# Loading a block of rows earlier and multiplying it later, and spreading layer 3 over 14 chunks for two tiles at a time

## The diff under test

Six things are changed together. (1) At the start, k1's five transfers are issued before those of k0 and of the later ids, quad 0's first half is loaded in three parts that the pair steps wait for one by one, and ScalarE issues its load after its last copy of k1. (2) k2 and the small weights are loaded after quad 1's diagonal. (3) The store and the load of quad n+3 are issued ahead of the diagonal of quad n+1. (4) A quad's `first` and `pair` steps stand later: `first` by 14 chunks, the four pairs by 10, 9, 7 and 6. (5) Layer 3 runs for two tiles at once (256 columns, except the last two tiles), in 14 parts from chunk 29 after the party's end. (6) ScalarE takes 4 chunks instead of 5 in blocks 2, 4, 6 and 8, and the second gram stands two chunks later.

The hunks on buffers, on the declarations of semaphores and on the numbering of tiles as parties in waits are left out.

```diff
 TB = P // BB
-TILES = BLOCKS // TB
+PARTIES = [*((first, 2 * TB) for first in range(0, BLOCKS - 2 * TB, 2 * TB)),
+           (BLOCKS - 2 * TB, TB), (BLOCKS - TB, TB)]
+ENDS = [first + size for first, size in PARTIES]
+PARTY = max(size for first, size in PARTIES)
+PARTY_OF_BLOCK = [i for i, (first, size) in enumerate(PARTIES) for k in range(size)]
 MC = QC // P
...
 PAIRS = ((0, 2), (2, 4), (4, 6), (6, 7))
+HALF_PARTS = (0, 2, 4, 7)
 NA = [5] * BLOCKS
+NA[2:10:2] = [4] * 4
 NA[BLOCKS - 2:] = [6, 7]
...
 AHEAD = [CHUNKS - n for n in ND]
-AHEAD[0:6] = 7, 6, 6, 6, 6, 6
+AHEAD[0] += 2
+for _b in range(1, 6):
+    AHEAD[_b] += 1
 LATE_SUMS = 5
...
 SLOTS = slots()
-GATHERS_AT = [min((QUADS - 2) * EACH, 3 + i // 2 + min(i // 10, EACH - 3)) for i in range(len(A_LIST) + 1)]
-FRONT = {"first": (-38,), "pair": (-30, -22, -13, -4), "layer1": (1, 3, 5, 7, 8, 10, 11), "scalars": (17,),
+_times = [b + a / NA[b] for b, a in A_LIST] + [BLOCKS]
+GATHERS_AT = [min((QUADS - 2) * EACH, 3 + int(_t * EACH / JB) + min(int(_t / 2), EACH - 3)) for _t in _times]
+FRONT = {"first": (-24,), "pair": (-20, -13, -6, 2), "layer1": (1, 3, 5, 7, 8, 10, 11), "scalars": (17,),
          "ec": (17,), "x1_high": (12,), "x1_low": (13,), "z1": (14,)}
...
               "ec": (-3,), "x1_high": (12,), "x1_low": (13,), "z1": (14,)}
-FRONT_OF_4 = {**FRONT, "first": (-17,), "pair": (-15, -11, -7, -2)}
-FRONT_OF_5 = {**FRONT, "first": (-26,), "pair": (-24, -18, -11, -4)}
+FRONT_OF_4 = {**FRONT, "first": (-17,), "pair": (-15, -11, -6, 2)}
 FRONT_OF_HALF = {"first": ((0, 5),), "pair": ((0, 6), (0, 7), (0, 8), (0, 9)),
...
               "ec": ((2, 1),), "x1_high": ((2, 10),), "x1_low": ((3, 0),), "z1": ((3, 2),)}
-FRONTS = {2: FRONT_OF_2, 3: FRONT_OF_3, 4: FRONT_OF_4, 5: FRONT_OF_5}
+FRONTS = {2: FRONT_OF_2, 3: FRONT_OF_3, 4: FRONT_OF_4}
 GB = 2
...
 GRAM_PLACES = [(GB * n + 3, 7) for n in range(GRAMS - 1)]
-GRAM_PLACES[0:2] = (4, 6), (6, 7)
+GRAM_PLACES[0:2] = (4, 6), (6, 9)
 GRAM_AT = {at: n for n, at in enumerate(GRAM_PLACES)}
-L3_AT = {(2, 1): 0, (2, 2): 1, (2, 3): 2, (2, 4): 3, (2, 5): 4}
-Z_AT = (2, 6)
+L3_FROM, L3_PARTS = 29, 14
+Z_AFTER = L3_FROM + L3_PARTS
+def chunks_after(b, u):
+    ended = sum(end <= b for end in ENDS[:-1])
+    return ended - 1, (b - ENDS[ended - 1] + 1) * CHUNKS + u if ended else -1
 def place(name, i, v):
...
                     sp.wait_ge(l1_step, GROUPS * (UNIT_OF_QUAD[n - 2] + 1))
-                if v != 0:
+                if v == 0:
+                    for first, end, landed in zip(HALF_PARTS, HALF_PARTS[1:], half_in):
+                        load_rows(sp, v, first, end, landed)
+                else:
                     load_rows(sp, v, FIRST, FIRST + 1, first_in[lane(v, 2)])
-                load_rows(sp, v, 0, GROUPS, groups_in[lane(v, 2)])
+                    load_rows(sp, v, 0, GROUPS, groups_in[lane(v, 2)])
             def place_diagonal(n):
...
             sp.dma_start(base_sb[:], base.rearrange("p (k g) -> p k g", g=EACH)).then_inc(ids_first_in, 16)
-            sp.dma_start(ids_all[:, 1:QUADS, :], ids_of[:, 1:QUADS, :]).then_inc(ids_in, 16)
-            sp.dma_start(k0s[:], k0_first).then_inc(k0_in, 16)
-            sp.dma_start(k0b[:], k0_second).then_inc(k0_in, 16)
             for part in range(K1_PARTS):
...
                 sp.dma_start(k1_raw[:, cols], k1_t[:, cols]).then_inc(k1_in[part], 16)
+            sp.dma_start(k0s[:], k0_first).then_inc(k0_in, 16)
+            sp.dma_start(k0b[:], k0_second).then_inc(k0_in, 16)
+            sp.dma_start(ids_all[:, 1:QUADS, :], ids_of[:, 1:QUADS, :]).then_inc(ids_in, 16)
             store(0)
...
             place_diagonal(0)
-            sp.dma_start(k2[:], k2_t).then_inc(k2_in, 16)
-            sp.dma_start(w3s[:], w3).then_inc(late_in, 16)
-            sp.dma_start(b1s[:], b1).then_inc(late_in, 16)
-            sp.dma_start(b2s[:], b2).then_inc(late_in, 16)
-            store(3)
+            store(UNIT_OF_QUAD[2])
+            load(UNIT_OF_QUAD[2])
             for n in range(QUADS):
-                if n + 2 < QUADS:
-                    load(UNIT_OF_QUAD[n + 2])
+                if n + 3 < QUADS:
+                    store(UNIT_OF_QUAD[n + 3])
+                    load(UNIT_OF_QUAD[n + 3])
                 if n + 1 < QUADS:
                     place_diagonal(n + 1)
-                if n + 3 < QUADS:
-                    store(UNIT_OF_QUAD[n + 3])
+                if n == 1:
+                    sp.dma_start(k2[:], k2_t).then_inc(k2_in, 16)
+                    sp.dma_start(w3s[:], w3).then_inc(late_in, 16)
+                    sp.dma_start(b1s[:], b1).then_inc(late_in, 16)
+                    sp.dma_start(b2s[:], b2).then_inc(late_in, 16)
             sp.wait_ge(l1_step, GROUPS * (len(UNITS) - 1))
...
                 ins.then_inc(g_done, 1)
-            def layer3(t, part):
-                if part == 0:
-                    pe.wait_ge(g_out, (t + 1) * TB // GB)
-                    at = GRAM_PLACES[(t + 1) * TB // GB - 1] if t < TILES - 1 else (BLOCKS, 0)
+            def layer3(i, first_field, end_field):
+                samples = PARTIES[i][1] * BB
+                if first_field == 0:
+                    pe.wait_ge(g_out, ENDS[i] // GB)
+                    at = GRAM_PLACES[ENDS[i] // GB - 1] if ENDS[i] < BLOCKS else (BLOCKS, 0)
                     pe.wait_ge(ec_ready, 1 + sum(at >= place("scalars", 0, v) for v in range(1, len(UNITS))))
-                    if t == 0:
+                    if i == 0:
                         pe.wait_ge(k2_in, 16)
-                size = M // len(L3_AT)
-                for m in range(part * size, (part + 1) * size):
-                    ins = nc.tensor.matmul(g_ps[:, 0:P], k2[:, m * P:(m + 1) * P], G[:, m, :],
+                for m in range(first_field, end_field):
+                    ins = nc.tensor.matmul(g_ps[:, 0:samples], k2[:, m * P:(m + 1) * P], G[:, m, 0:samples],
                                            start=(m == 0), stop=(m == M - 1))
-                if part == len(L3_AT) - 1:
+                if end_field == M:
                     ins.then_inc(z3_done, 1)
...
                         gram(GRAM_AT[b, u])
-                    if b >= TB and (b % TB, u) in L3_AT:
-                        layer3(b // TB - 1, L3_AT[b % TB, u])
+                    party, passed = chunks_after(b, u)
+                    if L3_FROM <= passed < L3_FROM + L3_PARTS:
+                        layer3(party, *(M * (passed - L3_FROM + k) // L3_PARTS for k in range(2)))
                     for name, i, v in front_steps(b, u):
...
             gram(GRAMS - 1)
-            for part in range(len(L3_AT)):
-                layer3(TILES - 1, part)
+            layer3(len(PARTIES) - 1, 0, M)
             (w1h, w2h, w3h, w1dh, dense_h), (w1l, w2l, w3l, w1dl, dense_l) = operands_hi, operands_lo
...
                 act.wait_ge(g_done, n + 1)
-                first = GB * n % TB * BB
+                i = PARTY_OF_BLOCK[GB * n]
+                first = (GB * n - PARTIES[i][0]) * BB
                 if first == 0 and n:
-                    act.wait_ge(z3_done, GB * n // TB)
+                    act.wait_ge(z3_done, i)
                 into = G[:, :, first:first + GB * BB].rearrange("p m (i h b) -> p h i b m", i=GB, h=2)
...
                 ins.then_inc(g_out, 1)
-            def take_z(t):
-                samples = slice(t * P, (t + 1) * P)
-                act.wait_ge(g_out, (t + 1) * TB // GB)
-                nc.scalar.copy(z[1][:, samples], G[:, M, :])
-                act.wait_ge(z3_done, t + 1)
-                nc.scalar.copy(z[2][:, samples], g_ps[:, 0:P]).then_inc(z_out, 1)
+            def take_z(i):
+                first, size = PARTIES[i]
+                samples = slice(first * BB, (first + size) * BB)
+                act.wait_ge(g_out, ENDS[i] // GB)
+                nc.scalar.copy(z[1][:, samples], G[:, M, 0:size * BB])
+                act.wait_ge(z3_done, i + 1)
+                nc.scalar.copy(z[2][:, samples], g_ps[:, 0:size * BB]).then_inc(z_out, 1)
             for part in range(CHUNKS):
...
                 nc.scalar.copy(k1_banks[part % len(k1_banks)][:], k1_raw[:, cols]).then_inc(k1_copied, 1)
-                if part == CHUNKS // 2:
+                if part == CHUNKS - 1:
                     act.wait_ge(stored[lane(0, 2)], stored_count(0))
...
                         take_gram(GRAM_AT[b, u])
-                    if b >= TB and (b % TB, u) == Z_AT:
-                        take_z(b // TB - 1)
+                    party, passed = chunks_after(b, u)
+                    if passed == Z_AFTER:
+                        take_z(party)
                     for name, i, v in front_steps(b, u):
...
                     dve.wait_ge(first_copied, v + 1)
+                if v == 0:
+                    if first in HALF_PARTS:
+                        dve.wait_ge(half_in[HALF_PARTS.index(first)], 16 * LOADS)
+                elif i == 0:
                     dve.wait_ge(groups_in[lane(v, 2)], loaded_count(v))
...
```

(34 more changed lines are left out.)

## The computation

```python
x0 = e = jnp.stack([tbl_m[ids[:, m]] for m in range(40)], axis=1)   # 1024 x 40 x 16
x = x0
for k in (k0, k1, k2):                  # k0: 128 x 40 x 40, k1 and k2: 128 x 128 x 40
    x = jnp.einsum('bhd,bmd,ohm->bod', x, x0, k)
    outputs.append(jnp.sum(x, axis=-1))
z = jnp.concatenate(outputs, axis=1)    # 1024 x 384
h = jnp.concatenate([z, dense_ctx], axis=1)
h = jnp.maximum(h @ W_top1 + b_top1, 0.0)
h = jnp.maximum(h @ W_top2 + b_top2, 0.0)
y = h @ W_top3
```

## Where the time went without the edit

| what | before |
|---|---|
| median of three runs | 1324.05 us |
| profiled execution, its own time | 1323.4 us |
| its span | 1321.7 us |
| granted TensorE clock, mean | 0.992 |
| TensorE busy | 1266.3 us (96%) |
| VectorE busy | 1009.3 us (76%) |
| GpSimd busy | 974.3 us (74%) |
| ScalarE busy | 881.9 us (67%) |

### One profiled run, no edit

One profiled execution on the slowest core, in us unless ns is written; L12 is line 12 of the kernel. 1 busy time (PEld: TensorE's weight loads), 2 busy tenths in 40 slices (PEclk: granted clock), 3 DMA queues, 4 the chain that ended last, 5 costly groups with the idle time before them and its releaser, 6 DMA issues.

```text
span 1321.7 us, 21251 instructions
## 1 busy us (share of the span) xinstructions
PE 1266.3 (96%) x5738; PEld 955.0 (72%) x5738; DVE 1009.3 (76%) x2924; ACT 881.9 (67%) x2861; POOL 974.3 (74%) x846
## 2 busy tenths in 40 slices
PE   1999999999999999999999999999999999999978
PEld 1766777777787777777777777877777777777766
DVE  4786886888878887788858888688876888688843
ACT  3676775777767776677657777677766777477832
POOL 7778896788868887688758888687876887655710
PEclk9998999999999999999999999999999999999989
DMA  6632332222321223223113323212232322120100
GB/s 175 158 74 73 75 71 49 67 68 69 69 51 37 60 65 69 66 69 66 41 36 69 68 68 69 60 27 61 65 69 66 69 65 49 30 66 3 45 0 1
DMA packets 130116, 81.20 MB, mean 61 GB/s; under 512 B 91131, under 2 KB 98811, under 8 KB 129868
## 3 DMA queue, kind: packets, MB, share of 16 engines
q1 hardware_dynamic: 119606, 77.08, 23.3%
q0 software_dynamic: 10240, 2.64, 2.8%
q10 hardware_dynamic: 150, 0.12, 0.0%
HBM read 73.23 MB, written 3.94 MB: 58 GB/s over the span
## 4 chain that ended last, share of the span: by engine, by line
PE 63%; DMA 18%; DVE 6%; POOL 6%; issue 4%; SPq 2%; ACT 1%; POOLq 0%; DVEq 0%
DMA rotated<-e_rows 11%; PE x_ps L482 9%; PE y_dve L503 8%; PE y_act L503 7%; PE y_dve L504 7%; PE y_act L504 7%; PE y_dve L505 7%; PE y_act L505 7%; PE g_ps L534 6%; POOL partial L445 4%; DMA e<-in_table,ids_all 3%; DVE partial L741 3%; DMA e_rows<-e 3%; PE g_ps L520 2%; SPq L321 2%
## 5 line engine op out<-in xcount | busy, mean ns | idle before, releaser
L625 ACT ACTIVATE scaled<-y_act,ec 128x128 f32<-128x128 f32 x2572 | 735.1, 370 | 351.8 <-PE y_act L505 348.9
L741 DVE SCALAR_TENSOR_TENSOR partial<-y_dve,ec,partial 128x128 f32<-128x128 f32 x2528 | 694.0, 341 | 237.5 <-PE y_dve L505 195.0
L445 POOL TENSOR_TENSOR partial<-partial,scaled 128x512 f32<-128x512 f32 x387 | 500.0, 1292 | 101.0 <-ACT scaled L625 73.5
L405 POOL DMA_INDIRECT e<-in_table,ids_all x320 | 306.8, 959 | 57.6 <-issue 24.3
L503 PE MATMUL y_dve<-k1h,x1h 128*128 128x512 f32 x637 | 319.5, 502 | 2.5 <-DVE partial L741 1.5
L503 PE MATMUL y_act<-k1h,x1h 128*128 128x512 f32 x643 | 281.6, 438 | 2.2 <-issue 2.2
L445 POOL TENSOR_TENSOR partial<-scaled 128x512 f32<-128x512 f32 x128 | 165.3, 1292 | 123.7 <-ACT scaled L625 118.8
L504 PE MATMUL y_act<-k1l,x1h 128*128 128x512 f32 x643 | 252.5, 393 | 0.0
L505 PE MATMUL y_act<-k1h,x1l 128*128 128x512 f32 x643 | 251.0, 390 | 0.0
L504 PE MATMUL y_dve<-k1l,x1h 128*128 128x512 f32 x637 | 250.6, 393 | 0.0
L505 PE MATMUL y_dve<-k1h,x1l 128*128 128x512 f32 x637 | 248.7, 390 | 0.0
(11 more groups left out here) (126 smaller groups left out, 649.0 us busy)
## 6 DMA issues: line engine op xcount, KB each, us to landing
rotated<-e_rows SPq DMA_DIRECT2D x93, 560.0 KB
rotated<-e_rows SPq DMA_DIRECT2D x93, 80.0 KB
e<-in_table,ids_all POOLq DMA_INDIRECT x320, 2.8
ebd<-ec SPq DMA_DIRECT2D x256, 10.0 KB
G<-in_k_t SPq DMA_DIRECT2D x5, 512.0 KB, 8.4
k<-in_k_t SPq DMA_DIRECT2D x1, 2560.0 KB, 16.8
e_rows<-e SPq DMA_DIRECT2D x31, 80.0 KB, 2.4
rotated<-e_half SPq DMA_DIRECT2D x6, 280.0 KB
```

The costliest lines, as they stand in the source:

```text
L405: pool.indirect_dma_start(e[n % 3][:, g * D:(g + 1) * D], None, table, bass.IndirectOffsetOnAxis(ap=ids_all[:, n, g:g + 1], axis=0))\
L445: nc.gpsimd.tensor_tensor(into, first, scaled[:, i % RING, :], ALU.add).then_inc(sum_step, 1)
L625: ins = nc.scalar.activation(scaled[:, i % RING, k * P:(k + 1) * P], y_act[i % YA][:, k * P:(k + 1) * P], ACT.Copy, scale=ec[n % 4][:, j, ...
L741: nc.vector.scalar_tensor_tensor(out=into, in0=y_dve[i % YD][:, k * P:(k + 1) * P], scalar=ec[n % 4][:, j, m:m + 1], in1=into if c else su ...
```

## A guess before measuring

The prediction took TensorE to bound the kernel from the first layer-2 matmul on. From 1324 us it took 1 (start), 8 (gram's wait) and 4 (early stretch) and added 2 (layer 3): 1313 us, range 1304 to 1323.

## Timing with the edit

The kernel now needs 1.6% less time.

The changed kernel takes 1301.3 us (median of four runs, 1300.08 to 1301.97) against 1322.72 us before: a ratio of 0.9837, 95% interval 0.9808 to 0.9866, or 21.4 us. The profiled execution took 1300.99 us, with a span of 1299.3 us where it had been 1321.7.

A forecast was written before the change was run, and what follows sets the result against it.

The forecast's parts named there:

- the gram's wait for VectorE's z: TensorE's gram waits 10.3 us in 11 pieces, put down to VectorE standing on late rows; 8 us expected back.
- the start: TensorE's 25.5 us wait for quad 0's rows; the reordered k1 and k0 were given 1 us.
- a later pair gives the load some 9 us more: Pairs ten chunks later were to give a load of rows some 9 us more, for 8 us back.
- The early stretch: From 33 to 132 us, TensorE's 6 us extra idle and 3.3 us from a 0.90 clock; 4 us to return.
- k2's transfer: Moving it out of the way, with fewer GpSimd chunks and a later second gram, was to return 4 us from 33 to 132 us.
- Layer 3 in more parts: 56 parts in place of 35 were to cost about 0.08 us each on TensorE, 2 us lost in all.
- the pair now at chunk 2 would delay z in every quad: Slower case: some 30 grams each wait 0.94 us, nothing won early; about 18 us more, 1342 us.
- TensorE is busy over 98% of nearly every stage outside the start and the tail: Premise that TensorE bounds the kernel from the first layer-2 matmul on, so only its waits can be won.
- Adding the parts: The terms were summed as separate: 1324 - 1 - 8 - 4 + 2 = 1313 us.

## Afterwards

### Why the prediction missed

The forecast was 1313 us, with a range of 1304 to 1323; the kernel took 1301.3 us. The direction and the main mechanism were right, and the size was not: 11 us were forecast and 21.4 came. The step that failed is the size of the largest term, the gram's wait for VectorE's z (8 us forecast, some 15 measured); behind it come layer 3 (2 us lost forecast, 1.4 won by the trace) and the start (1 against 2.8).

The main cause is the later place of the pair products: VectorE no longer stands on rows that are still being loaded (13.3 us before, 1.4 after), so its z is in time and the gram's wait for it, 10.3 us in the list before, is gone. With that step alone, put into the kernel before, the time went from 1323.4 us (median of 13 runs beside the experiments) to 1308.9 us; with that step alone taken back out of the changed kernel, it went from 1301.3 to 1325.5 us.

- *The gram's wait for z, said to come from VectorE standing on late rows: the cause right, the size not.* Of the listed 10.3 us, 8 were forecast to return. All of it did, and more: the groups of transposes and gram fell by 13.3 us. The list missed 3.0 us of this, mostly because it counts a wait only from the end that the transposes before it are listed with: four of them were listed for 0.44 us, while after the change the gram's first matmul started 0.20 us behind the first transpose. One wait of 2.07 us was also followed by 3.4 us at half clock, which costs another 1.7 us. 13.3 and 1.7 make 15 us, and the pairs alone measured 14.5 us. The term was mis-sized by nearly half. That a later pair gives the load some 9 us more was right: from a quad's last gather to its first pair 29.4 us passed in most quads after, and some 19.6 us before where nothing waited.
- *The early stretch, 4 us back: right in size, one of its causes wrong.* With ScalarE's old share of five chunks and the second gram at its old place the changed kernel took 1305.6 us, 4.3 us more. VectorE then stood 5.85 us on GpSimd's sums, TensorE stalled behind it and its granted clock was 0.57 in the mean of 3.4 us. The forecast also named k2's transfer as a cause. It stayed moved in that run and the stall came back, so that part falls; in the kernel before it was issued at 46 us and the stall came at 104.
- *The start, 1 us: undersized.* TensorE's first matmul came 2.8 us earlier, at 22.7 us. Which of the reordered transfers, or the load in three parts, gave this was not tried.
- *Layer 3 in more parts, 2 us lost: wrong, sign included.* The forecast read 0.31 us between two matmuls behind a part, against 0.23 elsewhere, as a price of each part. By the start times it is none. A part of 16 matmuls over 128 columns takes 1.79 us net (from its start to the second matmul behind it, less one step of 0.227 us), 0.112 each; a part of 6 over 128 columns takes 0.67 us, again 0.112 each; so nothing is paid for a part. The 0.08 us are read here as the part's own last matmul still running: 16 times 0.112 from 217.57 us gives 219.36, and the next start is 219.27. A part of 6 over 256 columns takes 1.30 us, 0.217 each, so double width costs almost double, and layer 3 between chunks went from 62.6 to 61.2 us in all, the same columns in fewer matmuls. That figure is read from the traces; layer 3 alone was not put back. The Trainium skill, page "Perfetto Trace Analysis", section "Tensor Engine Instruction (MATMUL, LD_WEIGHTS)", says that the profiler estimates the end of a matmul instead of observing it. The trace agrees: the 16 matmuls listed at 217.57 us for 1.95 us would end at 219.52, 0.25 us behind the start of the next one.
- *That the pair now at chunk 2 would delay z in every quad: it did not.* All 29 groups of transposes and gram take 1.11 us after, none longer.
- *That TensorE is busy over 98% of nearly every stage outside the start and the tail: too broad.* In three of the seven stages, from 33 to 132 us, it was 96, 96 and 90%. The forecast counted the 6 us of these stages further on, so the sum did not suffer.
- *Adding the parts, which the forecast did: only half right.* With the pairs in the new place the rest is worth 7.6 us (1308.9 to 1301.3). With the pairs in the old place the rest is worth nothing (ratio 1.0023, interval 0.9995 to 1.0051), though the start and the early stretch were shorter in that run too. Its trace shows where the gain went: VectorE waited for rows 20 times and 17.3 us instead of 13 times and 13.3 us, and the gram 17 times and 15.1 us instead of 11 times and 10.3 us. The gathers follow the layer-2 chunks, and where VectorE waited in that run the rows came 19.8 to 22.2 us after the quad's last gather was issued. So what TensorE saved in the chunks came back as a longer wait for rows. Part of it is layer 3. Before, it came after every fourth quad, and the pairs that follow it, of quads 7, 11, 15 and so on to 31, never waited: at quad 7 the pair came 22.6 us after the last gather was issued, at quad 9 19.6 us. With layer 3 after every eighth quad and the pairs in the old place, quads 7, 15 and 23 waited too (0.20, 0.87 and 0.96 us at 236, 547 and 855 us). This reading rests on the traces; layer 3 alone was not put back.

### What to carry to other kernels

When a load follows the computation by way of a gather, a store and a read back, measure the time from the gather to the landed rows, and place the first use later than that, in the order of every engine; here, from quad 6 on, up to 22 us were needed, and the earlier place gave up to 2.6 us less. A busy share of 96% did not make TensorE the engine that sets the pace alone: look at the chain of waits, and if it runs in a ring through transfers, mend the ring first. Here the other five changes were worth 7.6 us with the ring mended and nothing without. The wait list was a lower bound (10.3 us listed, 13.3 by start times): compare the length of the same group of instructions where it waits and where it doesn't, and add the half-clock stretches behind the waits.

### What was not expected of the hardware

A wait of about 1.5 us was followed by a stretch at the lower clock. In the changed kernel with the pairs back in their earlier places TensorE stood 1.53 us until 279 us, and from 280.0 to 283.4 us its granted clock was 0.50. Around the wait of 2.46 us that ended at 898.5 us it was 0.50 again (897.8 to 904.5), so there it fell before the wait had ended. Other waits as long, 1.66 and 1.49 us in the same run, were followed by no such stretch.
